# Half-precision products that nobody reads in TensorE's waits, and the norms' transposes in another PSUM bank

## The chip, the core and the metric

The kernel runs on one core of a Trainium2 chip. The metric is the device time of one execution in microseconds (us); less is better. Five engines work beside each other, each through its own queue in order: PE (TensorE: matrix products and transposes, the results go to one of eight PSUM banks), DVE (VectorE), ACT (ScalarE), POOL (GpSimd, which here only issues gathers from memory) and SP (SyncE, which issues the other transfers). An engine waits for another through a counter, a semaphore. The profile shows TensorE's granted clock as a share of 2.4 GHz: 0.5 is its lower level of 1.2 GHz, 1.0 its upper one.

## The reference

A tower of four layers on 16 sequences of 250 frames with 64 channels. Each layer adds an attention and a feed-forward block, most of them behind a norm:

```python
h = _L0_tok_ref(x, ...)                       # windows of 9 frames, weighted by a softmax: 242 tokens
h = h + _L0_attn_ref(_layernorm(h), ...)      # softmax attention
h = h + _L0_ffn_ref(_layernorm(h), ...)       # 6 of 64 experts (64x64 each), mixed
h = h + _L1_attn_ref(_layernorm(h), ...)      # linear attention, 16 heads
h = h + _L1_ffn_ref(_layernorm(h), ...)       # 1 of 8 experts, hidden size 256
h = h + _L2_attn_ref(_layernorm(h), ...)      # causal attention with rotary parts
h = h + _L2_ffn_ref(_layernorm(h), ...)       # product keys: 16 rows of a table of 4096 keys and values per token and head, 8 heads
h = h + _L3_attn_ref(_layernorm(h), ...)      # linear attention, 8 heads
h = h + _L3_ffn_ref(_layernorm(h), ...)       # half of the tokens go through a small network
```

In `_L2_ffn_ref` each token fetches `keys_table[ind]` and `values_table[ind]` with 16 indices for each of 8 heads and sums the rows with softmax weights. These rows are what POOL gathers.

## The kernel before, in words

A sequence has 242 tokens, handled as two tiles of 121 (P). The kernel works in turns k = 0 to 18, one sequence entering in each of the first 16, in a pipeline over four turns.

- **The front** of turn k (`front_vector`, `front_scalar`, `front_tensor`) takes sequence k from the windows to the product keys' scores. In its gaps it does the last layer of sequence k-3, cut into 18 numbered slots (`back_vector`, `back_scalar`, `back_tensor`), and sums of gathered rows (`sum_rows` on PE, `keep_sums` on ACT).
- **The heads** of turn k (`heads_tensor`, `dense_tensor`, `heads_scalar`) do the attention over the summed rows of sequence k-2, and two of the eight heads of sequence k-1 in a dense form: 32 steps of half-precision products of 128x128 with 484 columns against 0/1 matrices called "sel". DVE meanwhile picks sequence k's best 16 per head (`pick_vector`).
- **The turn's end** (`turned_tensor`) transposes the picked indices. DVE then writes them to `idxT` (L733).

**The gathers.** The other six heads' rows come by indirect DMA. POOL's whole program is `gather_pool`: for every sequence 182 gathers (L1112), in 12 units of 16, the last of 6. A unit goes to one of five slots of `rowbuf`. POOL waits for two things only: at a sequence's first gather for `idxT` of that sequence (`s_idx_ready`), and at a unit's first gather until PE has summed the unit five before it (`s_summed`). PE's `sum_rows` (L1133, L1139) waits in its turn for a unit to land.

**The order of the work** is written out by hand in each engine's function. `Count.due` spreads the 13 summing steps of a sequence over 21 places of a turn: nine of them in the turn after its indices are there, four in the next.

**What the change touches.** `ln_tensor` (L403 to L409) transposes a norm's output `y` and waits for ACT's copy, `ln_scalar` (L401); the transposes go to PSUM bank 4. `att_tensor` holds two waits for ACT (`s_att_exp`, `s_att_pTc`). In `front_tensor` PE waits among other things for `s_wblk` at the turn's start (L981), for DVE's products of the first expert layer (`s_l0_prod`, L1029), for slot 5 (L1034; the helper's products are L1586), for the linear attention's norm (`s_l1_kvn`, L1046), for the rotary parts and for the copies of the scores. `placed_tensor` (L1416) makes 16 products of 484 half-precision columns, each waiting for a table that DVE writes (`s_hot`). `turned_tensor` waits for the weights (`s_pk_wgt`). `Count.turn` sets what a turn holds.

Of the kernel before, what the change touches and what calls it, by code (L numbers as in the profile page):

```python
# [6 lines left out]
B, T_IN, C = 16, 250, 64  # L7
WIN = 9
T = T_IN - WIN + 1
# [74 lines left out]
class Count:  # L84


    def __init__(self):
        self.values, self.steps = {}, 0
        self.work, self.units, self.place = [], 0, 0
        self.heads, self.dense, self.back, self.of, self.items, self.points = False, False, False, 0, 0, 0  # L90

    def __call__(self, sem, n=1):
        self.values[sem.name] = self.values.get(sem.name, 0) + n
# [6 lines left out]
    def turn(self, k):  # L100


        carried = [(k - 2) * STEPS + u for u in range(STEPS - HELD, STEPS)] if 2 <= k <= B else []
        main = [(k - 1) * STEPS + u for u in range(STEPS - HELD)] if 1 <= k < B else []
        end = [(k - 1) * STEPS + u for u in range(STEPS)] if k == B else []
        self.work, self.units, self.place = carried + main + end, 0, 0
        self.heads, self.dense, self.items, self.points = 2 <= k < B + 2, 1 <= k <= B, 0, 0
        self.back, self.of = k >= 3, k - 3

    def due(self, places):  # L110

# [9 lines left out]
def tower(nc, x, xT, w64, w128, extra, lattice, pk_q, pk_k, rows, const, half, table, blocks, out):  # L121
# [12 lines left out]
    with ctx:  # L134
# [90 lines left out]
        def K(name, parts=P):  # L225
            a, b = pconst[name]
            return const_sb[0:parts, a:b]
# [9 lines left out]
        def tile(t):  # L237
            return slice(t * P, (t + 1) * P)
# [155 lines left out]
        def ln_scalar(act, seen, dst=None, units=0, parts=C, slot=None):  # L394
            act.wait_ge(s_ln_var, seen(s_ln_var))
            nc.scalar.activation(std[:], mv[:, :, 1], ACT.Sqrt, bias=eps[:]).then_inc(s_ln_std, 1)  # L396
            back_scalar(act, seen, slot)
            keep_sums(act, seen, seen.due(units))
            if dst is not None:
                act.wait_ge(s_ln_yT, seen(s_ln_yT))  # L400
                nc.scalar.activation(dst, ps[4][0:parts, 0:T], ACT.Copy).then_inc(s_yT_ready, 1)  # L401

        def ln_tensor(pe, seen, src, units=0, parts=C):  # L403
            sum_rows(pe, seen, seen.due(units))
            pe.wait_ge(s_ln_y, seen(s_ln_y))
            for t in range(2):
                last = nc.tensor.transpose(ps[4][0:parts, tile(t)], src[:, t], K("ident")[:, 0:P])  # L407
            last.then_inc(s_ln_yT, 1)
            pe.wait_ge(s_yT_ready, seen(s_yT_ready))  # L409


# [59 lines left out]
        def att_tensor(pe, seen, q, k, val, causal, slots):  # L471
            sims(pe, ps[1], q, k, causal).then_inc(s_att_sim, 1)
            back_tensor(pe, seen, slots[0])
            pe.wait_ge(s_att_exp, seen(s_att_exp))
            prs_T(pe, ps[2], 0, causal).then_inc(s_att_pT, 1)
            pe.wait_ge(s_att_pTc, seen(s_att_pTc))
            for t in range(2):
                own = range(1 if causal and t == 0 else 2)
                for j in own:
                    last = nc.tensor.matmul(ps[3][0:P, t * C:(t + 1) * C], prT[:, 0, slot(j, t):slot(j, t) + P],  # L480
                                            val(j), start=j == 0, stop=j == own[-1])
            last.then_inc(s_att_out, 1)
            back_tensor(pe, seen, slots[1])
# [494 lines left out]
        def front_tensor(pe, seen, b):  # L978
            if b:
                pe.wait_ge(s_idx_ready, 2 * b)  # L980
                pe.wait_ge(s_wblk, b)  # L981
            if b == 0:
                pe.wait_ge(s_tok_weights, 16)
# [28 lines left out]

            if seen.dense:
                pe.wait_ge(s_ranks, b)
            ln_tensor(pe, seen, y, units=1)
            nc.tensor.matmul(ps[0][0:64, 0:T], l0_a[:], yT, start=True, stop=True).then_inc(s_att_gT, 1)
            back_tensor(pe, seen, 1)
            pe.wait_ge(s_att_qk, seen(s_att_qk))
            att_tensor(pe, seen, qT[:, 0], yT, lambda j: y[:, j], False, (2, None))

            ln_tensor(pe, seen, y2, units=1, parts=2 * C)
            for t in range(2):
                last = nc.tensor.matmul(ps[3][0:P, 64 * t:64 * t + 64], yT[:, tile(t)], W("gate"), start=True, stop=True)
            last.then_inc(s_l0_logit, 1)
# [1 line left out]
            for n in range(16):  # L1026
                t, c = divmod(n, 8)
                if n >= 4:
                    pe.wait_ge(s_l0_prod, seen(s_l0_prod))  # L1029
                own = slice(C * (c % 2), C * (c % 2) + C)  # L1030
                nc.tensor.matmul(ps[(0, 1, 2, 4)[n % 4]][0:P, :], yT2[own, tile(t)], latt[own, 512 * (c // 2):512 * (c // 2) + 512],  # L1031
                                 start=True, stop=True).then_inc(s_l0_xw, 1)
            seen(s_l0_prod, 4)
            back_tensor(pe, seen, 5)  # L1034

            sum_rows(pe, seen, seen.due(2))
            pe.wait_ge(s_ln_y, seen(s_ln_y))
            ln_tensor(pe, seen, y, units=1)
            for t in range(2):
                last = nc.tensor.matmul(ps[3][0:P, 128 * t:128 * t + 128], yT[:, tile(t)], W("l1_kv"), start=True, stop=True)  # L1040
            last.then_inc(s_l1_qkv, 1)
# [1 line left out]
            back_tensor(pe, seen, 6)  # L1043
            sum_rows(pe, seen, seen.due(1))
            back_tensor(pe, seen, 7)
            pe.wait_ge(s_l1_kvn, seen(s_l1_kvn))  # L1046
            for t in range(2):
                last = nc.tensor.matmul(ps[1][0:64, 0:64], kvn[:, t, 0:64], kvn[:, t, 64:128], start=t == 0, stop=t == 1)
            last.then_inc(s_l1_kv, 1)
            pe.wait_ge(s_l1_q, seen(s_l1_q, 2))  # L1050
            pe.wait_ge(s_l1_m, seen(s_l1_m))
            nc.tensor.matmul(ps[1][0:64, 128:128 + T], m64[:, 0:64], qT[:, 0], start=True, stop=True).then_inc(s_l1_attT, 1)
            pe.wait_ge(s_l1_ret, seen(s_l1_ret))
            for t in range(2):
                last = nc.tensor.matmul(ps[3][0:P, C * t:C * t + C], qT[:, 1, tile(t)], W("l1_proj"), start=True, stop=True)
            last.then_inc(s_l1_proj, 1)
            back_tensor(pe, seen, 9)

            ln_tensor(pe, seen, y, units=1)
            for c in range(2):  # L1060
                last = nc.tensor.matmul(ps[0][:, c * T:(c + 1) * T], W("l1_w1", 128 * c, 128), yT, start=True, stop=True)
            last.then_inc(s_e_hT, 1)
# [14 lines left out]
                    .then_inc(s_e_y, 1)  # L1077
            sum_rows(pe, seen, seen.due(1))

            ln_tensor(pe, seen, y, units=1)  # L1080
            for n, w in enumerate((l2_qw, l2_kvw)):
                nc.tensor.matmul(ps[0][0:64, n * T:(n + 1) * T], w[:, 0:64], yT, start=True, stop=True)
                last = nc.tensor.matmul(ps[1][0:ROPE, n * T:(n + 1) * T], w[:, 64:80], yT, start=True, stop=True)
# [3 lines left out]
            last.then_inc(s_l2_v, 1)  # L1087
            back_tensor(pe, seen, 14)
            pe.wait_ge(s_l2_v, seen(s_l2_v, 2))
            pe.wait_ge(s_l2_rope, seen(s_l2_rope))  # L1090
            att_tensor(pe, seen, qT[:, 0], qT[:, 1], lambda j: v_sb[:, j, 0:C], True, (15, 16))

            ln_tensor(pe, seen, y2, units=1, parts=2 * C)
            for k in range(4):
                own = slice(C * (k % 2), C * (k % 2) + C)
                last = nc.tensor.matmul(ps[k][0:P, :], yT3[b % 3][own, tile(k // 2)], pk_w[own], start=True,
                                        stop=True)
                if k % 2:
                    last.then_inc(s_pk_sim, 1)
            pe.wait_ge(s_pk_copied, seen(s_pk_copied, 2))  # L1100


# [22 lines left out]
        def sum_rows(pe, seen, steps):  # L1125
            for n in steps:
                b, u = divmod(n, STEPS)
                pe.wait_ge(s_wblk, b + 1)
                if n:
                    pe.wait_ge(s_kept, n)  # L1130
                if u:
                    m = 32 * -(-size(u - 1) // 4)
                    last = nc.tensor.transpose(ps[7][:, 128:128 + m], dense[0:m], K("ident", m)[:, 0:m])  # L1133
                if u < UNITS:
                    pe.wait_ge(fetched[(b * UNITS + u) % SLOTS], landed(b * UNITS + u))
                    for a in range(4):
                        for i in range(a, size(u), 4):
                            g = i // 4
                            last = nc.tensor.matmul(ps[7][32 * g:32 * g + 32, 0:128], weights_of(b, u * GROUP + i),  # L1139
                                                    rowbuf[:, (b * UNITS + u) % SLOTS, i], start=a == 0,  # L1140
                                                    stop=a == min(4, size(u) - 4 * g) - 1)
                last.then_inc(s_summed, 1)
# [267 lines left out]
        def placed_tensor(pe, seen):  # L1410
            if not seen.dense:
                return
            for n in range(16):
                block, second = divmod(n, 2)
                pe.wait_ge(s_hot, seen(s_hot))
                nc.tensor.matmul(ps[4][:, 0:DENSE * T], half_of("place", 120 - 64 * second - 8 * block), hot[:, n % 4],  # L1416
                                 start=n == 0, stop=n == 15).then_inc(s_placed, 1)

        def dense_tensor(pe, seen, b, steps):

# [101 lines left out]
        def turned_tensor(pe, seen, b):  # L1522
# [12 lines left out]
            for h in range(DENSE):  # L1535
                for t in range(2):
                    at = h * T + t * P
                    nc.tensor.transpose(ps[0][:, at:at + P], dense_s[t][:, 128 * h:128 * h + 128], K("ident")[:, 0:P])
                    last = nc.tensor.transpose(ps[1][0:m, at:at + P], dense_m[t][:, m * h:m * h + m], K("ident")[:, 0:P])
            last.then_inc(s_ranks_T, 1)  # L1540
            pe.wait_ge(s_pk_wgt, seen(s_pk_wgt))
            ends_tensor(ps[3], wgtF[:, 0].rearrange("p h k -> p (h k)"))
            for t in range(2):
# [303 lines left out]
```

## Time and profile before

| | |
|---|---|
| median of 3 runs | 4037.14 us (4036.85 to 4047.91) |
| the profiled execution's own time | 4035.78 us |
| its span, first to last instruction | 4034.0 us |
| PE, DVE, POOL, ACT busy | 73%, 65%, 69%, 34% of the span |
| mean granted clock of TensorE | 0.726 |
| gathers | 2912, from 176.9 us to 3880.5 us |

The 1.78 us between span and own time lie around the program. Issuing a DMA counts as busy on POOL; the time between two of its instructions does not. In the views, "idle before" is an engine's idle time before an instruction, followed by what ended it; "issue" means that the engine waited for nothing the profile shows.

### The profile page before, as it was taken

The page shows a single profiled execution, that of the slowest core. Times are in us where ns is not written, and L with a number is a line of the kernel's source. Part 1 is how long each engine was busy: PE and PEld are TensorE (multiplying, and loading weights), DVE is VectorE, ACT ScalarE, POOL GpSimd, SP SyncE. Part 2 cuts the span into 40 slices and gives each one's busy share as a digit, 9 for nine tenths or more (in the row PEclk, how much of TensorE's full clock was granted, in tenths as well). Part 3 has the DMA queues.
Part 4 walks back from the last instruction along what each step waited for, and adds up shares of the span by engine and source line. Part 5 has one row for each costly group of instructions (what it writes and reads, how often), then busy time and mean ns, then how long its engine had stood idle before and what let it go on. Part 6 is the DMA issues. An engine that isn't in the chain of part 4 may idle for free.

```text
span 4034.0 us, 54201 instructions
## 1 busy us (share of the span) xinstructions
PE 2931.4 (73%) x16742; PEld 1741.7 (43%) x16742; DVE 2640.0 (65%) x12757; ACT 1364.7 (34%) x3555; POOL 2798.0 (69%) x2916
## 2 busy tenths in 40 slices
PE   5267677777778787787777788777777878784275
PEld 3134344453545444454444445454444535453143
DVE  4667657676867767685867767686776768674032
ACT  2122233343424243333433333342434423242133
POOL 0177677777777777777777777777777777777730
PEclk6558677685968777695867768596876869686575
DMA  3023222232323223232322223232222323232210
GB/s 82 13 59 84 65 74 80 65 91 53 95 60 85 70 70 85 59 89 60 89 65 74 80 64 90 54 94 60 79 74 64 89 53 94 52 85 60 58 53 1
DMA packets 123561, 279.33 MB, mean 69 GB/s; under 512 B 53676, under 2 KB 55724, under 8 KB 122886
## 3 DMA queue, kind: packets, MB, share of 16 engines
q0 software_dynamic: 93184, 191.03, 18.6%
q1 hardware_dynamic: 30086, 84.84, 6.7%
q8 instruction: 132, 2.16, 0.2%
q14 instruction: 159, 1.30, 0.1%
HBM read 274.68 MB, written 0.99 MB: 68 GB/s over the span
## 4 chain that ended last, share of the span: by engine, by line
PE 44%; DVE 38%; ACT 9%; issue 4%; POOL 3%; DMA 1%; SPq 0%; POOLq 0%; DVEq 0%
PE psum L1139 5%; PE psum L1444 4%; POOL rowbuf L1112 3%; DVE lw L591 3%; DVE kvn L597 3%; DVE qT L1179 3%; PE psum L1073 2%; DVE cr L833 2%; DVE lw L785 2%; DVE kT L1179 2%; DVE i L781 2%; PE psum L446 2%; DVE prT L1213 2%; DVE bv L828 2%; PE psum L421 1%
## 5 line engine op out<-in xcount | busy, mean ns | idle before, releaser
L1112 POOL DMA_INDIRECT rowbuf<-table,idxT x2912 | 2797.8, 961 | 1083.2 <-issue 881.7
L1179 DVE SCALAR_TENSOR_TENSOR qT<-psum,actT 128x484 f32<-128x484 f32 x256 | 167.7, 655 | 346.8 <-ACT actT L976 346.5
L1434 PE MATMUL psum<-ranks,half_sb 128*128 128x484 f16 x512 | 202.8, 396 | 261.8 <-DVE kT L1179 127.1
L1444 PE MATMUL psum<-qT,ring 128*128 128x242 f32 x1024 | 282.4, 402 | 0.0
L1139 PE MATMUL psum<-rowbuf,wmain 128*32 128x128 f32 x4608 | 213.4, 344 | 94.7 <-DMA rowbuf<-table,idxT 94.3
L1444 PE MATMUL psum<-kT,ring 128*128 128x242 f32 x1024 | 264.2, 382 | 0.0
L1031 PE MATMUL psum<-latt,yT 64*121 64x512 f32 x512 | 219.2, 880 | 45.9 <-DVE lw L591 45.9
L1434 PEld LDWEIGHTS psum<-ranks,half_sb 128*128 128x128 f16 x512 | 50.5, 99 | 447.2 <-DVE qT L1179 254.5
L976 ACT ACTIVATE sm<-psum 128x484 f32<-128x484 f32 x256 | 147.8, 577 | 251.1 <-PE psum L1430 251.1
L1444 PEld LDWEIGHTS psum<-qT,ring 128*128 128x128 f32 x1024 | 221.4, 216 | 20.0 <-issue 1.9
L1429 PE MATMUL psum<-score_hi,half_sb 128*128 128x484 f16 x512 | 202.8, 396 | 31.1 <-ACT actT L976 28.9
L1444 PEld LDWEIGHTS psum<-kT,ring 128*128 128x128 f32 x1024 | 199.8, 196 | 30.8 <-issue 5.7
L1139 PEld LDWEIGHTS psum<-rowbuf,wmain 128*32 128x32 f32 x4608 | 155.8, 137 | 127.4 <-DMA rowbuf<-table,idxT 95.8
L976 ACT ACTIVATE actT<-psum 128x484 f32<-128x484 f32 x256 | 146.9, 574 | 183.8 <-PE psum L1430 183.7
L1430 PE MATMUL psum<-score_lo,half_sb 128*128 128x484 f16 x512 | 201.6, 394 | 0.0
L396 ACT ACTIVATE std<-mv,eps 121x2 f32<-121x2 f32 x112 | 33.0, 294 | 456.6 <-DVE mv L380 456.0
L1179 DVE SCALAR_TENSOR_TENSOR kT<-psum,sm 128x484 f32<-128x484 f32 x256 | 166.7, 651 | 16.3 <-ACT sm L976 15.4
L407 PE MATMUL psum<-const_sb,y 121*64 121x121 f32 x192 | 58.2, 404 | 147.6 <-DVE y L390 147.5
L591 DVE TENSOR_TENSOR lw<-psum,sc 121x512 f32<-121x512 f32 x256 | 160.0, 684 | 2.6
L1031 PEld LDWEIGHTS psum<-latt,yT 64*121 64x121 f32 x512 | 92.3, 249 | 157.3 <-DVE lw L591 127.2
L1152 ACT ACTIVATE kvT<-psum 128x32 f32<-128x32 f32 (+2 forms) x224 | 43.4, 211 | 312.2 <-PE psum L1139 310.0
L597 DVE TENSOR_REDUCE kvn<-lw 121x32 f32<-121x2048 f32 x64 | 146.3, 2286 | 2.2
(365 smaller groups left out, 6395.0 us busy)
## 6 DMA issues: line engine op xcount, KB each, us to landing
ring<-blocks SPq DMA_DIRECT2D x128, 512.0 KB
rowbuf<-table,idxT POOLq DMA_INDIRECT x2912
xwin<-x SPq DMA_DIRECT2D x32, 272.2 KB
xT_sb<-xT SPq DMA_DIRECT2D x32, 62.5 KB
const_sb<-const SPq DMA_DIRECT2D x1, 1227.0 KB
half_sb<-half SPq DMA_DIRECT2D x1, 1182.0 KB, 25.4
rowbuf<-lattice SPq DMA_DIRECT2D x1, 1024.0 KB, 23.1
out<-h SPq DMA_DIRECT2D x16, 60.5 KB
```

Source lines behind the costliest of these rows:

```text
L446: last = nc.tensor.transpose(bank[0:P, slot(j, t):slot(j, t) + P], pr[:, i, t * T + j * P:t * T + (j + 1) * P], K("ident")[:, 0:P])
L591: nc.vector.tensor_tensor(lw[:, n % 4].rearrange("p (d e) -> p d e", d=8), ps[(0, 1, 2, 4)[n % 4]][0:P, :].rearrange("p (d e) -> p d e", d=8),
L597: nc.vector.tensor_reduce(kvn[:, t, 32 * (c // 4):32 * (c // 4) + 32], lw[:].rearrange("p b (d e) -> p (b d) e", d=8), AX.X, ALU.add).then ...
L976: nc.scalar.activation(expd[j % 2], ps[4][:, 0:DENSE * T], ACT.Exp, scale=1.0 / SCALE).then_inc(s_d_exp, 1)
L1031: nc.tensor.matmul(ps[(0, 1, 2, 4)[n % 4]][0:P, :], yT2[own, tile(t)], latt[own, 512 * (c // 2):512 * (c // 2) + 512], start=True, stop=Tr ...
L1112: pool.indirect_dma_start(rowbuf[:, n % SLOTS, i], None, table, bass.IndirectOffsetOnAxis(ap=idxT[b % 2][:, at:at + 1], axis=0))\
L1139: last = nc.tensor.matmul(ps[7][32 * g:32 * g + 32, 0:128], weights_of(b, u * GROUP + i), rowbuf[:, (b * UNITS + u) % SLOTS, i], start=a == 0,
L1179: nc.vector.scalar_tensor_tensor(masked[j % 2], ps[5][:, 0:DENSE * T], 64.0, expd[j % 2], ALU.is_gt, ALU.mult)\
L1429: nc.tensor.matmul(ps[4][:, 0:DENSE * T], half_of("sel", 128 * j), score_hi[:], start=True, stop=False)
L1430: nc.tensor.matmul(ps[4][:, 0:DENSE * T], half_of("sel", 128 * j), score_lo[:], start=False, stop=True)\
L1434: nc.tensor.matmul(ps[5][:, 0:DENSE * T], half_of("sel", 128 * j), ranks[:], start=True, stop=True)\
L1444: last = nc.tensor.matmul(ps[6][:, h * T:h * T + T], ring[:, load % RING, n % LOAD, h], masked[j % 2][:, h * T:h * T + T], start=j == 0 an ...
```

## The change

A new helper makes n products of 128x128 ("sel") with 484 half-precision columns ("sel" again) into a bank that is free at that place. Nobody reads them. It acts only in turns 3 to 15 (`seen.warm`), and stands in the PE queue just ahead of a wait. Counted from the calls, a turn has 171 of them:

| place | products in a turn |
|---|---|
| `front_tensor`'s start, before `s_wblk` | 4 |
| one after each of the 16 products of `placed_tensor` | 16 |
| `ln_tensor`, six calls: 8, 8, 8, 6, 14, 4 before `s_ln_y`, and 2 each before `s_yT_ready` | 48 + 12 |
| `att_tensor`, two calls: 3 before `s_att_exp`, 2 before `s_att_pTc` | 10 |
| first expert layer: 2 before each of 11 products, 26 after the last | 48 |
| linear attention: 9, 2, 2, 8 | 21 |
| before `s_l2_rope`, before `s_pk_copied`, in `turned_tensor` | 2 + 4 + 6 |

The norms' transposes and ACT's copies of them go from bank 4 to bank 0, as most of the new products take bank 4.

```diff
+        self.warm = False
...
-        self.back, self.of = k >= 3, k - 3
+        self.back, self.of, self.warm = k >= 3, k - 3, 3 <= k < B
...
-                nc.scalar.activation(dst, ps[4][0:parts, 0:T], ACT.Copy).then_inc(s_yT_ready, 1)
+                nc.scalar.activation(dst, ps[0][0:parts, 0:T], ACT.Copy).then_inc(s_yT_ready, 1)
...
+        def warm_tensor(pe, seen, n, bank=4):
+
+            for _ in range(n if seen.warm else 0):
+                nc.tensor.matmul(ps[bank][:, 0:DENSE * T], half_of("sel"), half_of("sel", 0, DENSE * T), start=True, stop=True)
...
-        def ln_tensor(pe, seen, src, units=0, parts=C):
+        def ln_tensor(pe, seen, src, units=0, parts=C, warm=0, bank=4):
             sum_rows(pe, seen, seen.due(units))
+            warm_tensor(pe, seen, warm, bank)
             pe.wait_ge(s_ln_y, seen(s_ln_y))
             for t in range(2):
-                last = nc.tensor.transpose(ps[4][0:parts, tile(t)], src[:, t], K("ident")[:, 0:P])
+                last = nc.tensor.transpose(ps[0][0:parts, tile(t)], src[:, t], K("ident")[:, 0:P])
             last.then_inc(s_ln_yT, 1)
+            warm_tensor(pe, seen, 2, bank)
             pe.wait_ge(s_yT_ready, seen(s_yT_ready))
...
             back_tensor(pe, seen, slots[0])
+            warm_tensor(pe, seen, 3)
             pe.wait_ge(s_att_exp, seen(s_att_exp))
             prs_T(pe, ps[2], 0, causal).then_inc(s_att_pT, 1)
+            warm_tensor(pe, seen, 2)
...
                 pe.wait_ge(s_idx_ready, 2 * b)
+                warm_tensor(pe, seen, 4, bank=2)
                 pe.wait_ge(s_wblk, b)
...
                 if n >= 4:
+                    if n > 4:
+                        warm_tensor(pe, seen, 2, bank=3)
                     pe.wait_ge(s_l0_prod, seen(s_l0_prod))
...
             seen(s_l0_prod, 4)
+            warm_tensor(pe, seen, 26, bank=3)
             back_tensor(pe, seen, 5)
...
             back_tensor(pe, seen, 7)
+            warm_tensor(pe, seen, 9)
             pe.wait_ge(s_l1_kvn, seen(s_l1_kvn))
...
             last.then_inc(s_l1_proj, 1)
+            warm_tensor(pe, seen, 8)
             back_tensor(pe, seen, 9)
...
+            warm_tensor(pe, seen, 4)
             pe.wait_ge(s_pk_copied, seen(s_pk_copied, 2))
...
                 nc.tensor.matmul(ps[4][:, 0:DENSE * T], half_of("place", 120 - 64 * second - 8 * block), hot[:, n % 4],
                                  start=n == 0, stop=n == 15).then_inc(s_placed, 1)
+                warm_tensor(pe, seen, 1, bank=5)
...
             last.then_inc(s_ranks_T, 1)
+            warm_tensor(pe, seen, 6, bank=3)
             pe.wait_ge(s_pk_wgt, seen(s_pk_wgt))
```

## Rows read from the trace of the kernel before

**Rows 1.** The page: engine busy times, POOL in 40 slices, the chain by engine.
```profile
PE 2931.4 (73%) x16742; PEld 1741.7 (43%) x16742; DVE 2640.0 (65%) x12757; ACT 1364.7 (34%) x3555; POOL 2798.0 (69%) x2916
...
POOL 0177677777777777777777777777777777777730
...
PE 44%; DVE 38%; ACT 9%; issue 4%; POOL 3%; DMA 1%; SPq 0%; POOLq 0%; DVEq 0%
```

**Rows 2.** All gathers, line L1112: duration min/median/max, first, last; POOL's idle by releaser.
```profile
L1112 POOL DMA_INDIRECT rowbuf<-table,idxT x2912: 940/944/1846, 176.9 to 3880.5; - x195
...
  issue: 881.7, 2893
  DVE idxT L729: 176.5, 1
  DVE idxT L733: 15.1, 6
  PE psum L1139: 9.9, 12
```

**Rows 3.** Timeline of POOL: start, duration, instruction, idle before it and releaser.
```profile
416.72 0.95 POOL L1112 DMA_INDIRECT rowbuf<-table,idxT  x1 [9.61 <-DVE idxT L733]
...
1672.53 1.28 POOL L1112 DMA_INDIRECT rowbuf<-table,idxT  x1 [0.30 <-issue]
...
2718.96 0.95 POOL L1112 DMA_INDIRECT rowbuf<-table,idxT  x1 [1.10 <-DVE idxT L733]
...
3694.56 0.95 POOL L1112 DMA_INDIRECT rowbuf<-table,idxT  x1 [6.60 <-PE psum L1139]
```

**Rows 4.** POOL's waits from 640 us to the end: total, times, longest.
```profile
POOL rowbuf L1112 <- PE psum L1139: 9.6, 11, 6.6
POOL rowbuf L1112 <- DVE idxT L733: 5.5, 5, 1.1
```

**Rows 5.** The chain of waits in order of time: PE's L1005, turns 8 and 9.
```profile
1806.64 2.28 PE psum L1005 x20
...
2038.68 2.28 PE psum L1005 x20
```

**Rows 6.** Gathers grouped by line: 640 to 1574 us, 1574 to 2503, 640 to 3646.
```profile
L1112 POOL DMA_INDIRECT rowbuf<-table,idxT x740 | 709.2, 958 | 225.5 <-issue 225.2 <-PE psum L1139 0.3
...
L1112 POOL DMA_INDIRECT rowbuf<-table,idxT x733 | 706.9, 964 | 223.4 <-issue 222.5 <-PE psum L1139 0.9
...
L1112 POOL DMA_INDIRECT rowbuf<-table,idxT x2371 | 2280.6, 962 | 725.8 <-issue 718.3 <-DVE idxT L733 4.4 <-PE psum L1139 3.0
```

**Rows 7.** Stretches of turn 8: length; busy PE, PEld, DVE, ACT, POOL; clock; DMA.
```profile
1861.50:1867.20 5.70, 5.70 (x45) 3.85 (x45) 3.88 (x10) 1.61 (x6) 4.17 (x6) 0.50 0.20 51
1793.96:1923.92 129.96, 100.87 (x501) 54.86 (x501) 78.30 (x239) 39.71 (x92) 98.87 (x103) 0.60 0.23 58
```

**Rows 8.** Timeline of PE in turn 8: start, duration, instruction, idle before it.
```profile
1799.79 4.00 PE L1416 MATMUL psum<-prT,half_sb 128*128 128x484 f16 x10
1804.05 0.69 PE L1416 MATMUL psum<-prT,half_sb 128*128 128x484 f16 x2 [0.25 <-DVE prT L1213]
...
1809.11 1.08 PE L1139 MATMUL psum<-rowbuf,wtail 128*32 128x128 f32 x32
...
1811.31 1.94 PE L1139 MATMUL psum<-rowbuf,wtail 128*32 128x128 f32 x32
...
1816.28 0.61 PE L407 MATMUL psum<-const_sb,y 121*64 121x121 f32 x2
...
1856.05 1.08 PE L1586 MATMUL psum<-i,cs 64*121 64x72 f32 x4 [7.53 <-DVE i L1265]
...
1898.43 0.40 PE L407 MATMUL psum<-const_sb,y 121*64 121x121 f32 x2 [3.55 <-DVE y L390]
...
1944.19 0.37 PE L1429 MATMUL psum<-score_hi,half_sb 128*128 128x484 f16 x1
1944.40 0.36 PE L1430 MATMUL psum<-score_lo,half_sb 128*128 128x484 f16 x1
```

More of the change, by code:

```diff
@@ L1014, in front_tensor @@
                 pe.wait_ge(s_ranks, b)
-            ln_tensor(pe, seen, y, units=1)
+            ln_tensor(pe, seen, y, units=1, warm=8)
             nc.tensor.matmul(ps[0][0:64, 0:T], l0_a[:], yT, start=True, stop=True).then_inc(s_att_gT, 1)
@@ L1019, in front_tensor @@
             att_tensor(pe, seen, qT[:, 0], yT, lambda j: y[:, j], False, (2, None))
-            ln_tensor(pe, seen, y2, units=1, parts=2 * C)
+            ln_tensor(pe, seen, y2, units=1, parts=2 * C, warm=8)
             for t in range(2):
@@ L1037, in front_tensor @@
             pe.wait_ge(s_ln_y, seen(s_ln_y))
-            ln_tensor(pe, seen, y, units=1)
+            ln_tensor(pe, seen, y, units=1, warm=8, bank=3)
             for t in range(2):
@@ L1049, in front_tensor @@
             last.then_inc(s_l1_kv, 1)
+            warm_tensor(pe, seen, 2)
             pe.wait_ge(s_l1_q, seen(s_l1_q, 2))
@@ L1052, in front_tensor @@
             nc.tensor.matmul(ps[1][0:64, 128:128 + T], m64[:, 0:64], qT[:, 0], start=True, stop=True).then_inc(s_l1_attT, 1)
+            warm_tensor(pe, seen, 2)
             pe.wait_ge(s_l1_ret, seen(s_l1_ret))
@@ L1056, in front_tensor @@
             last.then_inc(s_l1_proj, 1)
+            warm_tensor(pe, seen, 8)
             back_tensor(pe, seen, 9)
-            ln_tensor(pe, seen, y, units=1)
+            ln_tensor(pe, seen, y, units=1, warm=6)
             for c in range(2):
@@ L1078, in front_tensor @@
             sum_rows(pe, seen, seen.due(1))
-            ln_tensor(pe, seen, y, units=1)
+            ln_tensor(pe, seen, y, units=1, warm=14)
             for n, w in enumerate((l2_qw, l2_kvw)):
@@ L1089, in front_tensor @@
             pe.wait_ge(s_l2_v, seen(s_l2_v, 2))
+            warm_tensor(pe, seen, 2)
             pe.wait_ge(s_l2_rope, seen(s_l2_rope))
             att_tensor(pe, seen, qT[:, 0], qT[:, 1], lambda j: v_sb[:, j, 0:C], True, (15, 16))
-            ln_tensor(pe, seen, y2, units=1, parts=2 * C)
+            ln_tensor(pe, seen, y2, units=1, parts=2 * C, warm=4)
             for k in range(4):
```

## The prediction, made before the changed kernel was run

> **What bounds the kernel now.** The engine rows are read first. No engine is busy for more than 73% of the span, and the chain that ended last gives PE 44%, DVE 38% and POOL 3% [rows 1]. Taken alone that says: PE and DVE hand the work to and fro, and a quicker PE shortens the kernel. The clock of the front points the same way: in turn 8 the 130 us before the heads had PE busy for 100.87 us at a mean clock of 0.60 [rows 7].
>
> The row of POOL's 40 slices says something else: 7 in every slice from the third to the last but one [rows 1]. So the gathers come next. There are 2912, the first at 176.9 us, the last at 3880.5 us [rows 2]. A median gather takes 0.944 us, and POOL needs 0.30 us from one to the next for which it waits for nobody: 881.7 us over 2893 gaps [rows 2]. Between first and last lie 3703.6 us; the gathers before the last take about 2797 us (POOL's busy 2798.0 us [rows 1] less one) and those gaps 881.7 us, 3679 us together. What is left is the 25.0 us in which POOL waited: 15.1 us for `idxT` (L733) and 9.9 us for PE's sums (L1139) [rows 2]. **POOL is occupied for 99.3% of that stretch.** Its share of 69% hides this, as the time between its instructions doesn't count as busy.
>
> So two things run side by side at nearly one pace. A turn of the other engines takes 232.04 us (one step of turn 8 to the same of turn 9 [rows 5]). POOL's 182 gathers of a sequence at 0.962 us and 0.303 us between them (718.3 us over 2371 [rows 6]) take 230.2 us. From turn 11 on POOL is ahead and waits at each turn's end for the indices: five gaps of 1.10 us, where 0.30 us would be there anyway [rows 3, 4].
>
> The most that any change to PE can bring is thus what POOL still waits after turn 3 begins. Ahead of the first gather (176.9 us) and behind the last (153.5 us to the span's end) the new products aren't there (turns 3 to 15 only).
>
> **The change part by part.**
>
> *The price of one product.* Products of this size start 0.205 us apart at the upper clock (1944.19 to 1944.40) and 0.40 us apart at the lower (ten in 4.00 us) [rows 8]. A turn has 171: 35 us at 2.4 GHz, 68 us at 1.2 GHz. The front's PE is idle for 129.96 - 100.87 = 29.1 us [rows 7].
>
> *Does the clock rise?* Being busy isn't enough: 5.70 us in which PE was busy throughout, with small float32 products and 32-column sums, stayed at 0.50 [rows 7]. Ten of the wide half-precision products back to back at 1.2 GHz were followed by two that together took 0.69 us, the upper level [rows 8]. The new products are of that kind, so I take it that the clock is up for most of the front, not all: after `placed_tensor`, PE's work for some microseconds is L1005 and sums.
>
> *What PE gives back.* At the upper clock a unit's sum takes 1.08 us where it takes 1.94 at the lower [rows 8], a factor of 0.56. All of the front's 100.87 us at 0.60 would shrink to about 60 us at 1.0. With 35 us of new products PE is then occupied for 95 us of the 130 us, so there is room. Not all of the 40 us lies on the path: DVE paces the first expert layer and `placed_tensor`.
>
> *Where the products lie.* Some waits cover them. Ahead of slot 5 there are 26 x 0.205 = 5.3 us, and PE waits for 7.53 us there. The 14 ahead of the fifth norm take 2.9 us in a wait of 3.55 us. In `placed_tensor` two products and two new ones take 0.82 us per pair where DVE delivers a pair in 0.95 us (0.69 + 0.25) [rows 8]. Some don't: at the first norm PE has no idle time (1816.28), so 8 x 0.205 = 1.6 us come on top; but the unit sums ahead of it are what made PE late, and two of them at the upper clock give back 1.7 us [rows 8]. Place by place I come to a chain some 8 us a turn shorter, an estimate between 22 us shorter (clock up throughout) and 35 us longer (all at 0.40 us, no gain).
>
> *What waits behind them.* No wait is added on any engine, and ACT, DVE, POOL and SP get no instruction more. Only PE's own queue stands behind a filler: the sums, which free POOL's slots, and the transposes for `idxT`.
>
> *Bank 0 for the norms* costs nothing: as many transposes and copies of the same size; bank 0's earlier readers are already waited for. Bounds: 0 on either side, since neither count nor size nor wait changes.
>
> *What it is worth at the end.* The chain has to become only 0.8 us a turn shorter (1.10 - 0.30 [rows 3]) to be out of POOL's way. Five gaps then shrink from 1.10 to 0.30 us: 4.0 us. The 6.60 us at 3694.56 goes as well, in which POOL waits in turn 16 for sums, as the turn begins earlier against the gathers: 6.3 us. The other ten waits for L1139 are 0.30 us each (9.6 - 6.6 over ten [rows 4]) and are no more than the usual gap. The 9.61 us at 416.72 lies in turn 1 and stays [rows 3]. The late thing next is the landing of rows: PE then waits for units.
>
> *What can't be read off: the long gathers.* Some take 1.28 us and more [rows 3], beside DVE's work; which ones are hit depends on how the two lie in time, and the change shifts that. From turn 3 to 15 the mean is 2280.6 / 2371 = 0.962 us; the stretches range from 0.958 (turns 3 to 6) to 0.964 (turns 7 to 10) [rows 6]. All 2371 at the one end make 8 us less, at the other 6 us more. I take 4 us less: the low mean stems from turns in which POOL didn't wait for the turn's end, as then.
>
> **The sum**, against the profiled execution (span 4034.0 us, own time 4035.78, which is 1.36 us under the median of 4037.14): 4034.0 - 4.0 - 6.3 - 4 = 4019.7, and 1.78 around it: **4021.5 us**, with 4017.2 to 4031.4 from the long gathers alone. That is 0.39% below the median; what a measurement can tell from no change is 0.3%, 12.1 us, so the line is 4025.0 us.
>
> **The rivals.**
>
> *Fillers at the lower clock (slower).* Place: PE's queue in the front, ahead of `s_ln_y` and `s_l1_kvn`. If the clock doesn't hold, each filler costs 0.40 us and the products behind it come late. Against it: they are the kind of work behind which the clock rose [rows 8]. For it: 29.1 us of idle time against 68 us. Between 22 us gained and 35 us lost a turn, it decides once about four in ten (22 of 57) of the front is at the lower clock; each microsecond then comes 13 times. With half of it there: (35 - 22) / 2 = 6.5 us x 13 = 85 us, about 4120 us. Chance 0.12.
>
> *The front sets the end after all.* Then the whole gain would count: 22 us x 13 = 286 us, about 3750 us. Against it is POOL's row: it would need gathers at a pace that no stretch shows. Chance 0.02. The Trainium skill, "TensorE: Matmul & The Clock Gate", section Terms, prices a throttled clock as the throttled time times (1 - K/N); for turn 8's front that is 104 us at half, 52 us, and over 13 turns some 680 us. By that rule the time would come out near 3360 us; the trace bears it out for PE's own work (1.94 to 1.08 us), but not for a kernel with another engine full.
>
> *The change doesn't do what it says.* The fillers just fit into the waits and the clock rises too seldom to shorten the chain by 0.8 us: 4036 us. Chance 0.04.
>
> **How the numbers follow.** My own case has 0.82. Within it the bound of 4025.0 lies inside what the long gathers leave open, nearer to the upper end: 0.52 below it, 0.30 within 0.3%. Faster is 0.52 + 0.02 = 0.54, no change 0.30 + 0.04 = 0.34, slower 0.12. The range runs from 4011 (the low end of the gathers and a shorter stretch behind the last) to 4045 (a chain a little too long in some turns); what is left out is most of the slower case and the 0.02.
>
> **What would show it.** Right: the gaps of 1.10 and 6.60 us are gone, POOL waits for 10 us or less from first gather to last, the front's clock is 0.8 or more, PE's L1139 waits for landings in the middle turns, which it doesn't now, and the kernel is faster by far less than PE's work. Wrong: gaps for L733 of several microseconds in every turn, with the fillers at 0.40 us; or a gather that takes less than 0.94 us.

## The result and the profile after

The changed kernel took 4094.05 us (median of 4 runs, 4079.51 to 4097.02) against 4042.52 us (4036.85 to 4048.07, 4 runs) of the kernel before beside it: a ratio of 1.012 with an interval of 1.0089 to 1.0151. It is slower; the forecast was 4021.5 us. The profiled execution took 4092.43 us, its span is 4090.6 us, and the mean clock rose from 0.726 to 0.814.

The page of the changed kernel (busy times, POOL's 40 slices, the chain by engine, and the two groups of the first expert layer) answers to [rows 1]:

```profile
PE 3273.0 (80%) x18965; PEld 1773.6 (43%) x18965; DVE 2644.4 (65%) x12757; ACT 1357.2 (33%) x3555; POOL 2793.5 (68%) x2916
...
POOL 0277777777777777777777777777777777776730
...
PE 50%; DVE 32%; ACT 9%; issue 4%; POOL 3%; DMA 1%; SPq 0%; POOLq 0%; DVEq 0%
...
L1044 PE MATMUL psum<-latt,yT 64*121 64x512 f32 x512 | 379.4, 959 | 27.4 <-DVE lw L601 27.4
...
L601 DVE TENSOR_TENSOR lw<-psum,sc 121x512 f32<-121x512 f32 x256 | 168.7, 688 | 217.0 <-PE psum L1044 214.8
```

POOL's waits in the changed kernel (engine, line, waited for; total, times, longest) answer to [rows 2]:

```profile
POOL rowbuf L1132 <- issue: 881.9, 2894, 0.3
POOL rowbuf L1132 <- DVE idxT L739: 176.8, 1, 176.8
POOL rowbuf L1132 <- DVE idxT L743: 79.0, 14, 9.6
POOL rowbuf L1132 <- PE psum L1159: 6.0, 3, 5.4
```

Behind the first gather POOL waits 79.0 + 6.0 = 85.0 us where it waited 25.0 us, 60.0 more. Its busy time is 4.5 us less, and the ends and usual gaps are 1.1 us more: 56.6 us, the whole of 4090.6 - 4034.0. So the end is still set through POOL, which now waits for the indices (L743) at every turn's end from turn 3 on, mostly 6.1 us: the other engines' turn has become longer. A full turn takes 234.2 us (chain, PE's L1016 in turns 8 and 9), where [rows 5] have 232.04:

```profile
1836.98 2.28 PE psum L1016 x20
...
2071.17 2.28 PE psum L1016 x20
```

The last line of the page's fence above says where. In the first expert layer DVE multiplies 256 products (16 a sequence) with weights. In the kernel before this group is

```profile
L591 DVE TENSOR_TENSOR lw<-psum,sc 121x512 f32<-121x512 f32 x256 | 160.0, 684 | 2.6
```

DVE waited 2.6 us there in all; now it waits 217.0 us, 214.8 of them for PE's product (L1044). From the start of the first of the 16 DVE products to that of the last it is 33.6 us in each turn from 3 to 15, where it was 16.4 us: 17.2 us a turn, 13 x 17.2 = 224 us. This time is called the layer's below.

PE in the first expert layer of turn 8, kernel before (start, duration, instruction, idle before; a float32 product is two instructions, so x16 is eight products):

```profile
1832.58 6.33 PE L1031 MATMUL psum<-latt,yT 64*121 64x512 f32 x16
1840.78 1.96 PE L1031 MATMUL psum<-latt,yT 64*121 64x512 f32 x3 [1.86 <-DVE lw L591]
```

The same in the changed kernel:

```profile
1860.68 1.98 PE L1044 MATMUL psum<-latt,yT 64*121 64x512 f32 x8
1864.05 1.12 PE L1044 MATMUL psum<-latt,yT 64*121 64x512 f32 x2 [1.39 <-DVE lw L601]
1865.10 0.68 PE L407 MATMUL psum<-half_sb 128*128 128x484 f16 x2
1865.71 2.06 PE L1044 MATMUL psum<-latt,yT 64*121 64x512 f32 x2
1867.70 0.99 PE L407 MATMUL psum<-half_sb 128*128 128x484 f16 x2
1868.62 2.06 PE L1044 MATMUL psum<-latt,yT 64*121 64x512 f32 x2
1870.61 0.99 PE L407 MATMUL psum<-half_sb 128*128 128x484 f16 x2
```

Before, eight products took 6.33 us, 0.79 us each, mostly at the lower clock (0.50 in the layer's first 4 us, 0.88 in the next 4). Now one takes 2.06 us, and with its two fillers (the new products, L407) the next starts 2.91 us later (1865.71 to 1868.62). Two things have come together. A product alone takes 2.06 us at 1.2 GHz, and 0.79 is less than half of that: before, neighbours ran side by side. They alternate between rows 0 to 63 and 64 to 127 of the array (`own`, by `c % 2`). The first four products of the changed kernel, with no filler between them, still do so: 1.98 us at the upper clock. And the clock was down. Windows of 4 us from the layer's start (length; busy PE, PEld, DVE, ACT, POOL; clock; DMA):

```profile
1860.68:1864.68 4.00, 2.62 (x12) 0.95 (x10) 3.69 (x18) 1.88 (x3) 3.09 (x4) 1.00 0.18 51
1864.68:1868.68 4.00, 4.00 (x9) 0.79 (x7) 3.93 (x4) 0.00 (x0) 3.08 (x4) 0.60 0.22 61
1868.68:1872.68 4.00, 4.00 (x7) 1.03 (x6) 1.44 (x3) 0.00 (x0) 3.09 (x4) 0.50 0.18 53
...
1880.68:1894.68 14.00, 14.00 (x20) 2.63 (x19) 5.73 (x6) 0.00 (x0) 10.65 (x12) 0.50 0.19 53
```

It fell behind PE's wait for DVE (1.39 us) and stayed at 0.50 to the layer's end, with PE busy throughout. The front around the layer was at the upper clock for the most part (0.88 from 1833 to 1860 us, 0.91 from 1900 to 1953). Over the whole front of turn 8 the clock is 0.80, so with two levels 0.40 of it, some 53 of 133 us, lies at the lower one, 31 of them in this layer. The whole front in the same columns:

```profile
1826.05:1959.29 133.24, 124.96 (x665) 56.50 (x664) 76.72 (x233) 39.08 (x92) 101.24 (x106) 0.80 0.21 58
```

### The profile page after: what moved, and what is told of

Same layout as the page of the kernel before. It is cut to its first block, busy times and chain, and to the rows that moved or that the text cites. A ratio compares the mean times of both kernels' runs of the same rounds, so it can differ in the third digit from the quotient of the medians.

```text
span 4090.6 us, 58621 instructions
## 1 busy us (share of the span) xinstructions
PE 3273.0 (80%) x18965; PEld 1773.6 (43%) x18965; DVE 2644.4 (65%) x12757; ACT 1357.2 (33%) x3555; POOL 2793.5 (68%) x2916
## 4 chain that ended last, share of the span: by engine, by line
PE 50%; DVE 32%; ACT 9%; issue 4%; POOL 3%; DMA 1%; SPq 0%; POOLq 0%; DVEq 0%
PE psum L407 11%; PE psum L1044 7%; PE psum L1159 5%; PE psum L1465 4%; POOL rowbuf L1132 3%; DVE qT L1199 3%; DVE cr L843 2%; DVE i L791 2%; DVE lw L795 2%; DVE kT L1199 2%; DVE bv L838 1%; PE psum L1455 1%; PE psum L454 1%; PE psum L1436 1%; ACT actT L986 1%
## 5 line engine op out<-in xcount | busy, mean ns | idle before, releaser
L407 PE MATMUL psum<-half_sb 128*128 128x484 f16 x2223 | 671.0, 422 | 21.3 <-ACT pr L974 20.8
L1044 PE MATMUL psum<-latt,yT 64*121 64x512 f32 x512 | 379.4, 959 | 27.4 <-DVE lw L601 27.4
L407 PEld LDWEIGHTS psum<-half_sb 128*128 128x128 f16 x2223 | 201.9, 104 | 455.9 <-issue 311.0
L601 DVE TENSOR_TENSOR lw<-psum,sc 121x512 f32<-121x512 f32 x256 | 168.7, 688 | 217.0 <-PE psum L1044 214.8
L1465 PE MATMUL psum<-qT,ring 128*128 128x242 f32 x1024 | 272.6, 391 | 0.0
L1159 PE MATMUL psum<-rowbuf,wmain 128*32 128x128 f32 x4608 | 180.0, 305 | 90.8 <-DMA rowbuf<-table,idxT 90.3
L1159 PEld LDWEIGHTS psum<-rowbuf,wmain 128*32 128x32 f32 x4608 | 133.7, 121 | 115.7 <-DMA rowbuf<-table,idxT 92.0
L1044 PEld LDWEIGHTS psum<-latt,yT 64*121 64x121 f32 x512 | 100.4, 260 | 175.2 <-DVE lw L601 134.3
```

The lines of the kernel that those rows point to most:

```text
L407: nc.tensor.matmul(ps[bank][:, 0:DENSE * T], half_of("sel"), half_of("sel", 0, DENSE * T), start=True, stop=True)
L601: nc.vector.tensor_tensor(lw[:, n % 4].rearrange("p (d e) -> p d e", d=8), ps[(0, 1, 2, 4)[n % 4]][0:P, :].rearrange("p (d e) -> p d e", d=8),
L1465: last = nc.tensor.matmul(ps[6][:, h * T:h * T + T], ring[:, load % RING, n % LOAD, h], masked[j % 2][:, h * T:h * T + T], start=j == 0 an ...
```

## The experiments

The theory after the result: a filler of full height (all 128 rows of the array) between two products of half height (64 rows) keeps them from running side by side, which is called parting below, and the clock, once down in this layer, stays down there; both together cost the time. Rivals: the fillers' own time, bank 0, the length of the other fillers, and POOL not being the bound at all. Unless said otherwise an edit is made to the changed kernel. None of the ten leaves out or changes any part of the reference's computation: fillers write banks that nobody reads.

**e1: no fillers in the loop.** The 22 of the loop are removed, 149 a turn stay.

```diff
                 if n >= 4:
-                    if n > 4:
-                        warm_tensor(pe, seen, 2, bank=3)
                     pe.wait_ge(s_l0_prod, seen(s_l0_prod))
```

> The changed kernel without the 22 products that stand between the 16 products of the first expert layer; the other 149 a turn stay. Pairing theory (the new products keep two neighbours of that layer from running side by side): the layer's DVE products come every 0.6 to 1.3 us again where they now come every 2.91 us, the chain gets some 15 us a turn shorter than the changed kernel's 235.5 us, falls under POOL's 230 us, and POOL sets the end: 4021 us (4012 to 4032), the gaps of 1.1 to 7.4 us for the indices gone. Rival, filler time (the 22 cost only their own 0.40 us each, 8.9 us a turn): the same end, as 235.5 - 8.9 is under 230 as well. Rival, loss elsewhere (bank 0, or the products ahead of the norms): 4080 us or more.

Measured: 4020.35 us, ratio to the kernel before 0.9939 (0.9918 to 0.996), span 4020.4. The layer is back at 16.3 us. POOL's waits and DVE's group:

```profile
POOL rowbuf L1130 <- issue: 885.6, 2906, 0.3
POOL rowbuf L1130 <- DVE idxT L739: 177.2, 1, 177.2
POOL rowbuf L1130 <- DVE idxT L743: 12.6, 1, 12.6
POOL rowbuf L1130 <- PE psum L1157: 1.2, 4, 0.3
...
L601 DVE TENSOR_TENSOR lw<-psum,sc 121x512 f32<-121x512 f32 x256 | 158.9, 683 | 2.2
```

DVE's 217.0 us of waiting are 2.2 us, and behind its first gather POOL waits once for more than the usual gap, in turn 1, where there are no fillers. Without these 22 products of 171 the whole loss is gone, and more.

**e2: the same fillers at the pairs' borders.** Four ahead of every second product, 20 in the loop.

```diff
-                    if n > 4:
-                        warm_tensor(pe, seen, 2, bank=3)
+                    if n > 4 and n % 2 == 0:
+                        warm_tensor(pe, seen, 4, bank=3)
```

> The changed kernel with four of the new products ahead of every second product of the first expert layer (20 in place of 22), so that each pair on opposite halves of the rows stays together. Pairing theory: a pair takes about 1.6 us and its four fillers 1.6 us at the lower clock, less at the upper, so DVE's products come every 1.2 to 1.6 us on the mean, and the time is 4021 us (4012 to 4040). Filler time: 20 of 22 are still there, the stage stays near 2.8 us a product, and the time is that of the changed kernel within 15 us, 4080 to 4095 us.

Measured: 4021.38 us, 0.9942 (0.9922 to 0.9962), layer 16.3 us. The clock in turn 8, in windows like those above:

```profile
1818.74:1822.74 4.00, 2.58 (x13) 0.95 (x11) 3.69 (x18) 1.89 (x3) 3.08 (x4) 1.00 0.19 49
1822.74:1826.74 4.00, 4.00 (x12) 1.20 (x10) 3.93 (x4) 0.00 (x0) 2.92 (x4) 0.61 0.19 49
1826.74:1830.74 4.00, 4.00 (x18) 1.20 (x16) 3.97 (x5) 0.00 (x0) 2.95 (x4) 0.96 0.19 49
```

Twenty fillers in place of 22 cost nothing that shows where they don't part a pair, so their own time alone isn't the cause. The clock falls at the same place (0.61), but comes back.

**e3 and e4: the loop's fillers alone, wide and narrow.** Added to the kernel before: 22 of 484 columns (e3), 22 of 32 columns (e4).

```diff
+                    if n > 4:
+                        warm_tensor(pe, seen, 2, bank=3)
                     pe.wait_ge(s_l0_prod, seen(s_l0_prod))
```

> The kernel before with those 22 products alone (484 columns, bank 3, turns 3 to 15). Pairing theory: every product of the layer from the sixth on takes 2.9 us as in the changed kernel where DVE needs 1.2 us on the mean, some 16 us a turn, 13 turns: about 4245 us (4200 to 4270). Filler time: 0.79 + 0.81 = 1.6 us a product against DVE's 1.2 us, 4.4 us a turn, about 4095 us.

> The kernel before with the same 22 products cut from 484 to 32 columns. Pairing theory: a product of 32 columns parts the neighbours as well as a wide one, so each product of the layer still takes about 2.06 us by itself: 0.9 us a product more than DVE's pace, 9.5 us a turn, about 4160 us (4110 to 4190). Filler time: 22 products of 32 columns cost next to nothing, 4034 to 4045 us.

Measured, in one profiled run each: e3 4070.45 us (span 4068.6), e4 4111.78 us (span 4110.0); 11 runs of the kernel before beside them took 4028.46 to 4054.62 us. In e3 the layer takes 19.5 us in the mean, not the 30 and more that I had reckoned with: the clock is up in it, and a parted product takes 1.12 us. PE of e3 in turn 8:

```profile
1866.85 0.58 PE L407 MATMUL psum<-half_sb 128*128 128x484 f16 x2
1867.36 1.12 PE L1039 MATMUL psum<-latt,yT 64*121 64x512 f32 x2
1868.41 0.58 PE L407 MATMUL psum<-half_sb 128*128 128x484 f16 x2
1868.92 1.12 PE L1039 MATMUL psum<-latt,yT 64*121 64x512 f32 x2
```

In e4 it takes between 16.6 and 24.2 us, 22.9 in the mean, with whole stretches at the lower clock. PE of e4 in turn 4:

```profile
939.91 0.24 PE L407 MATMUL psum<-half_sb 128*128 128x32 f16 x2
940.08 2.06 PE L1039 MATMUL psum<-latt,yT 64*121 64x512 f32 x2
942.07 0.24 PE L407 MATMUL psum<-half_sb 128*128 128x32 f16 x2
942.24 2.06 PE L1039 MATMUL psum<-latt,yT 64*121 64x512 f32 x2
```

Two narrow fillers add 0.10 us between products (942.24 - 940.08 - 2.06), and yet each product takes its full 2.06 us. The filler's length is not what parts them; e4, with less filler time than e3, is slower by 41 us. The miss of e3 in size shows that parting at the upper clock makes the layer only some 3 us longer; the changed kernel's 17.2 us need the lower clock as well. At that clock the fillers' own time counts too, as PE and not DVE then paces the layer: a product comes every 2.16 us with narrow fillers (942.24 - 940.08) and every 2.91 us with the changed kernel's wide ones. An estimate for the 11 parted products: 11 x 0.75 = 8 us of the 17.2 are the fillers' own time, the rest is the parting.

**e5: bank 0 alone.** The kernel before, with only the norms' transposes moved.

```diff
-                nc.scalar.activation(dst, ps[4][0:parts, 0:T], ACT.Copy).then_inc(s_yT_ready, 1)
+                nc.scalar.activation(dst, ps[0][0:parts, 0:T], ACT.Copy).then_inc(s_yT_ready, 1)
...
-                last = nc.tensor.transpose(ps[4][0:parts, tile(t)], src[:, t], K("ident")[:, 0:P])
+                last = nc.tensor.transpose(ps[0][0:parts, tile(t)], src[:, t], K("ident")[:, 0:P])
```

> The kernel before with the norms' transposes in bank 0 and no new product. Both theories of the loss: no change, within 0.3% of the kernel before run beside it. If bank 0 costs (a wait of the transposes for what still stands in it): slower by up to 1%, and a turn of 233 us or more.

Measured: 4037.91 us, 0.9996 (0.9976 to 1.0015). No cost that shows.

**e6: more fillers where they lie in a wait.** e1 with 66 in place of 26 behind the loop.

```diff
-            warm_tensor(pe, seen, 26, bank=3)
+            warm_tensor(pe, seen, 66, bank=3)
```

> The run without the 22 products in the loop, with 66 in place of 26 of the new products behind the loop, ahead of slot 5: 40 more, 8.2 us of PE a turn at the upper clock, of which the wait there covers about 2 us. POOL theory (the gathers set the end and the chain has some 10 us a turn to spare): the time stays that of the run without the loop's products, 4020 us (4012 to 4030), and POOL still has no gap behind turn 3. Chain theory (the other engines set the end): 6 us x 13 turns more, about 4100 us.

Measured: 4022.31 us, 0.9963 (0.9947 to 0.9979); POOL again waits only in turn 1. Forty more products a turn, some 8 us of PE at 0.205 us, change nothing that shows: with the layer mended the other engines have slack, and POOL sets the end.

**e7: the parting stays, the clock is held.** Eight more fillers, in PE's wait ahead of the fifth product.

```diff
-                    if n > 4:
-                        warm_tensor(pe, seen, 2, bank=3)
+                    warm_tensor(pe, seen, 2 if n > 4 else 8, bank=3 if n > 4 else 5)
```

> The changed kernel with eight more of the new products (bank 5) ahead of the fifth product of the first expert layer, where PE waits for DVE and the clock fell; the 22 in the loop stay. Clock theory (the layer is stuck at 1.2 GHz because the clock falls in that wait, and parted products can't raise it): the clock holds through the layer, DVE's 16 products take about 19.5 us where they take 33.6 us in the changed kernel, POOL sets the end, 4021 us (4012 to 4032). If the parting alone made the loss: the 16 products stay above 25 us and the time above 4060 us.

Measured: 4020.26 us, 0.9967 (0.9951 to 0.9983). Windows from the layer's start in turn 8:

```profile
1820.06:1824.06 4.00, 4.00 (x19) 1.65 (x18) 3.69 (x18) 1.88 (x3) 3.03 (x4) 1.00 0.19 49
1824.06:1828.06 4.00, 4.00 (x11) 0.91 (x10) 3.93 (x4) 0.00 (x0) 2.84 (x4) 1.00 0.20 53
1828.06:1832.06 4.00, 4.00 (x12) 1.07 (x10) 3.82 (x5) 0.00 (x0) 3.09 (x4) 1.00 0.18 49
```

All 22 loop fillers are there and every pair is parted, yet the layer takes 19.3 us and the kernel is as fast as e1. So parting alone, 3 us a turn, is within the slack; it needs the lower clock to hurt.

**e8: the layer is entered at the lower clock.** The 8 fillers ahead of the norm before it are removed.

```diff
-            ln_tensor(pe, seen, y2, units=1, parts=2 * C, warm=8)
+            ln_tensor(pe, seen, y2, units=1, parts=2 * C, warm=0)
```

> The changed kernel without the eight new products ahead of the second norm, so that the first expert layer is entered at the lower clock as in the kernel before; the 22 in the loop stay. Clock theory: the first products at 1.2 GHz raise the clock as they did before, it holds, the 16 products take about 20 us, and the time is 4021 to 4032 us, though products that were to raise the clock were taken away. If the parting alone made the loss: 33 us for the layer and 4085 us or more.

Measured: 4022.73 us, 0.9965 (0.9953 to 0.9977), layer 19.4 us in the mean. Windows in turn 8:

```profile
1816.47:1820.47 4.00, 4.00 (x11) 1.54 (x10) 3.72 (x16) 1.59 (x2) 3.09 (x4) 0.59 0.20 53
1820.47:1824.47 4.00, 4.00 (x12) 0.91 (x11) 3.93 (x5) 0.00 (x0) 2.95 (x4) 1.00 0.17 49
```

The layer's first pairs now run at the lower clock and take so long that PE has no wait for DVE (4.00 us busy of 4.00); the clock rises behind them and stays at 1.00 through the same parted products that stayed at 0.50 in the changed kernel. Eight fillers less make the kernel faster by 71 us by the medians, and by 63 us by the ratios to the kernel before that ran beside each (1.012 and 0.9965).

**e9 and e10: fillers of half height in the loop.** As many, as wide, but on 64 rows: those of the product ahead (e9) or of the product behind (e10, `c % 2` in place of `1 - c % 2`).

```diff
-                    if n > 4:
-                        warm_tensor(pe, seen, 2, bank=3)
+                    for _ in range(2 if n > 4 and seen.warm else 0):
+                        half = slice(C * (1 - c % 2), C * (1 - c % 2) + C)
+                        nc.tensor.matmul(ps[3 if half.start == 0 else 5][:, 0:DENSE * T], half_of("sel")[half, :], half_of("sel", 0, DENSE * T)[half, :], start=True, stop=True)
```

> The 22 loop fillers of the changed kernel cut to half their height: each takes 64 rows of the array, those of the product ahead of it. Nothing of the reference is left out. Theory (a filler parts two products because it needs rows that the product ahead still holds, and PE's queue is in order): the filler waits for the product ahead, the next product stands behind it, so the products stay parted: at 1.2 GHz one product in 2.06 us or more (2.4 to 2.9 with the fillers), the layer 30 to 34 us and the kernel 4070 to 4095 if the clock is down, 17 to 20 us and 4018 to 4026 if it is up. Rival one (only a product of full height, another division of the array, parts them): the products run side by side again, layer 16.4 to 17 us, 4020 to 4023, and pairs within 0.4 us of each other. Rival two (any instruction between two products parts them, whatever its rows): as the theory here, but also in the run with the other half.

> The same with fillers on the rows of the product behind them, which the product ahead leaves free. Nothing of the reference is left out. Theory (rows held): the fillers run beside the product ahead and the next product starts 0.4 to 0.8 us after it, beside it; a pair in some 2.9 us at 1.2 GHz, 1.43 us a product, layer 16.4 to 19 us, 4018 to 4026. Rival one (only full height parts them): the same here. Rival two (any instruction between parts them): 2.06 us plus 0.8 us a product at 1.2 GHz, layer 30 to 34 us and 4070 to 4095, or if the clock is up 17 to 20 us with products that start 1.0 us or more apart.

Measured: e9 4024.27 us, 0.995 (0.9937 to 0.9964); e10 4020.62 us, 0.9937 (0.9915 to 0.996); layer 16.3 us in every turn of both. PE of e9 in turn 8 (single instructions; a product is two of them, 0.43 us apart at the upper clock):

```profile
1823.30 0.59 PE L1045 MATMUL psum<-latt,yT 64*121 64x512 f32 x1
1823.33 0.36 PE L1042 MATMUL psum<-half_sb 64*128 64x484 f16 x1
1823.54 0.59 PE L1045 MATMUL psum<-latt,yT 64*121 64x512 f32 x1
1823.73 0.57 PE L1042 MATMUL psum<-half_sb 64*128 64x484 f16 x2
1823.97 0.76 PE L1045 MATMUL psum<-latt,yT 64*121 64x512 f32 x2
```

A product starts at 1823.54, while the one before it is in its second half (1823.30 to 1823.89), and fillers run beside both. Within a pair the products start some 0.60 us apart, more than the 0.4 us that rival one had said; DVE's products, which PE waits for there, come at that pace too. In e10 they overlap in the same way. My theory of e9, that a filler on held rows blocks the queue, falls: neither half parts the products. "Any instruction between them" falls too. What is left is rival one: of the products tried, only one over all 128 rows parts them. The Trainium skill, "TensorEngine Tiling (Array Packing)", section Key Properties, says that changing the tiling mode, not just the tile, drains TensorE. These runs agree: 19.3 us with full height (e7) and 16.3 us with half height (e9), both at a clock of 1.00 in turn 8. The prediction did not weigh this rule.

## Why the prediction was wrong, point by point

- **The step that failed** stands in "What PE gives back": "DVE paces the first expert layer". With it the loop's 22 products got no cost there, and "Where the products lie" doesn't name them. DVE paced the layer only because PE's products ran two at a time; that could be read from 0.79 us a product before. With fillers between them, and the clock down, PE paces it at 2.91 us: 17.2 us more a turn. It took both: with the pairs parted but the clock up (e7, e8) the time is 4020 to 4023 us, and with the clock falling but no pair parted (e1, 0.65 and 0.50 in the second and third 4 us of turn 8's layer) it is 4020 us. The rest of the turn gave back 13.6 us (from PE's first product of the layer in turn 4 to that in turn 14 a turn grew by only 3.6 us, 231.3 to 234.8 in the mean), where I had reckoned with 8 us in all.
- **"Does the clock rise?"** Right around the layer (0.88 to 0.91), though the whole front came to 0.80 only. Wrong at one place: to "the clock is up for most of the front, not all" it names L1005 and sums as exceptions. The costly one was the expert layer, where PE's work had just been stretched. So one of its signs of being right came (the front's clock at 0.8 or more) in a kernel that was slower, and one of being wrong came by half: gaps for the indices at each turn's end, but with most of the front's time at the upper clock.
- **The rival "Fillers at the lower clock"** had the sign, and its 4120 us lies near the measured time by luck. Its condition was just met: 0.40 of turn 8's front was at the lower clock, four in ten. But by its own scale that is next to no loss (0.40 x 57 - 22 = 0.8 us a turn, some 10 us in all), and its 85 us belong to half of the front. The place is another, too: the loss lies in the expert layer, not ahead of `s_ln_y` and `s_l1_kvn`. The 22 and 35 us a turn from which it reckons have no working in the prediction.
- **"The front sets the end after all"** is out: e6, e7 and e10 end at 4020 to 4022 us with different fillers, clocks and layer lengths.
- **POOL's floor** was right: with the layer mended the time is the forecast's. That the sum comes within 1 us is in part luck, as two misses cancel (e1 against the profile before): POOL's waits, the usual gaps counted in, are 7.3 us less (25.0 to 13.8, and 881.7 to 885.6), though that of turn 1 grew by 3.0, which I had left as it was, so the rest is 10.3 us less, as in 4.0 + 6.3; gathers 2797.8 to 2790.5 us, 7.3 less where I took 4; the ends 1.0 more: 4020.4 of span, 4019.7 predicted.
- **Bank 0 at nothing** was right as far as the noise lets one see (e5). The 0.8 us a turn, from which POOL is the bound again, fits: where the mean turn grew POOL waited at the turns' ends, and where it shrank (e1, 231.3 to 229.1 us) it didn't. No run lies near enough to test the 0.8 itself.

Open: why the clock falls behind the same wait in the changed kernel and not in e9, and why parted products keep either level there. In turn 4 of e4 the clock fell among the parted products themselves, without a wait of PE (1.00 from 927.03 to 930.44 us, then 0.50, PE busy throughout). The rows show that it is so, not what decides it. No run here joined e2's order with fewer fillers elsewhere. The seven edits of the changed kernel (e1, e2, e6 to e10) end at 4020.3 to 4024.3 us, and the noise doesn't tell them apart; e1 is the simplest.

## What to carry to other kernels

Before putting work into an engine's gaps, look whether its own instructions there overlap: a group whose time per instruction is under the time of one alone is running side by side, and can be parted. Put fillers of full height behind a pair and not inside it, and read the stage's clock and not the mean, which rose here from 0.726 to 0.814 while the kernel got slower. And where another engine is full (POOL, 99% occupied at 69% busy), a quicker front is worth at most what that engine waits, 25 us here, while a slower one costs every microsecond beyond that engine's own pace.

## What the hardware did that I had not expected

- Two half-height float32 products on opposite rows run side by side (0.79 us each, mostly at 1.2 GHz). A full-height product between them, even one of 32 columns, makes each take 2.06 us at 1.2 GHz and 1.12 us at 2.4 GHz. Half-height products between them left them side by side (e9 and e10, at a clock of 1.00 in turn 8).
- PE busy for 100% of 30 us at a clock of 0.50, and the same sequence of products and fillers in two other runs (e7, e8) at 1.00.
- More fillers raised the clock and lost time; eight fewer ahead of the layer (e8) or eight more in it, ahead of the fifth product (e7), each brought more than 60 us.
